# A causal mask moved from a vector add into a TensorE product, and softmax sums taken one batch later

## What was changed

The mask is copied once by ScalarE, four times side by side and with an identity matrix, into float32r tiles. For each batch TensorE first multiplies the identity with the mask into each of the four score banks, and the score products accumulate on top. VectorE takes the maxima straight from PSUM and subtracts them while reading PSUM a second time; the separate add is gone, and the banks are released by the subtraction. Sum and reciprocal of a batch move to the next turn of VectorE, in front of the normalisation.

```diff
-        causal = at(21320, L, rows=L)
+        causal, ident_r = at(21420, KD, L, rows=L, dt=F32R), at(21420 + KD * L, L, rows=L, dt=F32R)
+        causal_in = at(21320, L, rows=L)
...
             def attn1_tensor(b, prev, old, e):
                 if b is not None:
+                    pe.wait_ge(sc_read, b + 2)
+                    for r in range(4):
+                        pe.matmul(PS[0:L, r, 0:KD * L], ident_r, causal.rearrange("p c k -> p (c k)"), start=True, stop=False)
                     pe.wait_ge(qkb, b * 2 + 2)
-                    pe.wait_ge(sc_read, b + 2)
                     for c in range(KD):
                         for r in range(4):
                             rows = slice(r * DH, (r + 1) * DH)
                             last = pe.matmul(PS[0:L, r, c * L:(c + 1) * L], QB[e][rows, c, :], KB[e][rows, c, :],
-                                             start=True, stop=True)
+                                             start=False, stop=(c == KD - 1))
                     last.then_inc(sc_full, 1)
...
+            act.wait_ge(s_wd2, 48)
+            act.activation(causal, causal_in.unsqueeze(1).to_broadcast([L, KD, L]), ACT.Copy)
+            act.activation(ident_r, ident[0:L, 0:L], ACT.Copy)
...
-                    act.wait_ge(sc_dve, b * 2 + 2)
+                    act.wait_ge(sc_read, b + 3)
                     act.activation(SM[e], SM[e], ACT.Exp, scale=float(DH) ** -0.5).then_inc(sc_exp, 1)
...
-            v.wait_ge(s_wd2, 48)
...
             def attn1_vector(b, prev, old, e):
                 if b is not None:
                     v.wait_ge(sc_full, b + 1)
-                    v.tensor_tensor(SM[e].rearrange("p (r c) k -> p r c k", r=4),
-                                    PS[0:L, 0:4, 0:4 * L].rearrange("p r (c k) -> p r c k", c=4),
-                                    causal.unsqueeze(1).unsqueeze(1).to_broadcast([L, 4, 4, L]), ALU.add)\
-                        .then_inc(sc_read, 1)
-                    v.wait_ge(sc_read, b + 3)
-                    v.reduce_max(S1[e][:, 0, :], SM[e], AX).then_inc(sc_dve, 1)
-                    v.wait_ge(sc_dve, b * 2 + 1)
-                    v.tensor_tensor(SM[e], SM[e], S1[e][:, 0, :].unsqueeze(2).to_broadcast([L, H1, L]), ALU.subtract)\
-                        .then_inc(sc_dve, 1)
+                    scores = PS[0:L, 0:4, 0:4 * L].rearrange("p r (c k) -> p r c k", c=4)
+                    top = S1[e][:, 0, :].rearrange("p (r c) -> p r c", r=4)
+                    v.tensor_reduce(top, scores, AX, ALU.max).then_inc(sc_dve, 1)
+                    v.wait_ge(sc_dve, b + 1)
+                    v.tensor_tensor(SM[e].rearrange("p (r c) k -> p r c k", r=4), scores,
+                                    top.unsqueeze(3).to_broadcast([L, 4, 4, L]), ALU.subtract).then_inc(sc_read, 1)
                 if prev is not None:
+                    v.wait_ge(sc_exp, prev + 1)
+                    v.reduce_sum(S1[1 - e][:, 1, :], SM[1 - e], AX).then_inc(ri_ready, 1)
+                    v.wait_ge(ri_ready, prev * 2 + 1)
+                    v.reciprocal(S1[1 - e][:, 2, :], S1[1 - e][:, 1, :]).then_inc(ri_ready, 1)
+                    v.wait_ge(ri_ready, prev * 2 + 2)
                     v.wait_ge(pv_full, prev + 1)
...
-                if b is not None:
-                    v.wait_ge(sc_exp, b + 1)
-                    v.reduce_sum(S1[e][:, 1, :], SM[e], AX).then_inc(ri_ready, 1)
-                    v.wait_ge(ri_ready, b * 2 + 1)
-                    v.reciprocal(S1[e][:, 2, :], S1[e][:, 1, :]).then_inc(ri_ready, 1)
-                    v.wait_ge(ri_ready, b * 2 + 2)
```

More of the change, by code:

```diff
@@ L632, in _ @@
                 sp.dma_start(dst, src.rearrange("(k p) o -> p k o", p=P)).then_inc(s_wd2, 16)
-            sp.dma_start(causal, mask_d).then_inc(s_wd2, 16)
+            sp.dma_start(causal_in, mask_d).then_inc(s_wd2, 16)
             def load_values(b, e):
```

## The program it belongs to

```python
# 16 heads of 32; q, k, v are (B, T, H, Dh); rotary embedding is applied to q and k
scores = jnp.einsum('bhqd,bhkd->bhqk', q, k) * scale
causal = jnp.triu(jnp.ones((T, T), dtype=bool), k=1)
scores = jnp.where(causal[None, None], -jnp.inf, scores)
attn = jax.nn.softmax(scores, axis=-1).astype(v.dtype)
out = jnp.einsum('bhqk,bhkd->bhqd', attn, v)
return out.transpose(0, 2, 1, 3).reshape(B, T, C) @ Wo.T
```

## Where the time went without the edit

| What | Value |
|---|---|
| Median of 3 runs | 2240.95 us (2240.21 to 2244.8) |
| Profiled execution, its own time | 2242.42 us, span 2240.8 us |
| PE busy over the span | 2014.1 us (90%) |
| DVE busy over the span | 1523.7 us (68%) |
| ACT busy over the span | 897.1 us (40%) |
| Self attention, first scores to last transposed output | 1449.25 to 1543.28 us |

### Its profile

The page is one execution under the profiler, slowest core; times in us unless marked ns, Lnnn a source line. Parts: engine busy times, 40 slices in busy tenths (PEclk is TensorE's granted clock), DMA queues, the critical chain, the costliest instruction groups (busy, mean ns, idle before and its releaser), DMA issues.

```text
span 2240.8 us, 27519 instructions
## 1 busy us (share of the span) xinstructions
PE 2014.1 (90%) x9777; PEld 1353.1 (60%) x9777; DVE 1523.7 (68%) x2085; ACT 897.1 (40%) x1434; POOL 91.3 (4%) x134
## 2 busy tenths in 40 slices
PE   5899999899999879899999998899799999969986
PEld 2444444455666559777777784386488885534443
DVE  2799999777676743799999933273477771156674
ACT  2544344322112123688888821131266662011221
POOL 0000000011110101100000020000000000000000
PEclk9999999999999979999999999957899999989998
DMA  5566665462323312899999930000675520300000
GB/s 194 173 206 195 194 186 182 108 247 88 126 83 100 115 58 72 302 360 360 361 358 360 356 121 0 1 0 1 216 229 163 185 94 1 155 0 5 10 5 11
DMA packets 122973, 334.91 MB, mean 149 GB/s; under 512 B 31960, under 2 KB 61388, under 8 KB 105356
## 3 DMA queue, kind: packets, MB, share of 16 engines
q1 hardware_dynamic: 114540, 309.98, 40.2%
q0 software_dynamic: 8352, 23.87, 3.2%
HBM read 270.88 MB, written 62.92 MB: 149 GB/s over the span
## 4 chain that ended last, share of the span: by engine, by line
PE 67%; DVE 15%; issue 11%; ACT 5%; DMA 2%; POOL 1%; SPq 0%; DVEq 0%; ACTq 0%
PE PS L1144 6%; PE PS L906 6%; PE PS L815 5%; PE PS L826 4%; PE PS L929 3%; PE PS L1161 3%; PE PS L1037 3%; PE PS L910 3%; DVE ARENA L1665 3%; DVE ARENA L1649 2%; PE PS L960 2%; PE PS L1116 2%; PE PS L1123 2%; PE PS L1005 2%; PE PS L1049 2%
## 5 line engine op out<-in xcount | busy, mean ns | idle before, releaser
L1849 DVE TENSOR_TENSOR SPLIT<-REST,SPLIT 128x1024 fp32r<-128x1024 f32 x244 | 295.2, 1224 | 31.8 <-ACT SPLIT L1301 20.4
L1301 ACT ACTIVATE SPLIT<-REST 128x1024 fp32r<-128x1024 f32 x244 | 256.3, 1060 | 59.9 <-PE PS L933 37.4
L906 PE MATMUL PS<-SPLIT 128*128 128x512 f32 x640 | 172.4, 391 | 1.5 <-issue 1.5
L1433 ACT ACTIVATE SQ<-PS,ARENA 100x722 f32<-100x722 f32 x128 | 110.5, 864 | 70.3 <-DVE ARENA L2046 70.0
L2046 DVE TENSOR_REDUCE ARENA<-PS 100x1 f32<-100x722 f32 x128 | 115.9, 905 | 32.0 <-PE PS L1037 31.3
L906 PEld LDWEIGHTS PS<-SPLIT 128*128 128x128 f32 x640 | 121.0, 189 | 27.0 <-issue 1.8
L1144 PE MATMUL PS<-ARENA 128*128 128x512 f32 (+1 forms) x336 | 135.6, 564 | 0.7 <-ACT ARENA L1491 0.7
L1037 PE MATMUL PS<-SPLIT 128*100 128x362 f32 x512 | 119.9, 358 | 17.0 <-ACT SQ L1433 8.3
L768 PE MATMUL PS<-ARENA,ident 128*128 128x400 f32 x256 | 104.2, 531 | 31.4 <-DVE ARENA L1665 31.3
L749 PE MATMUL PS<-ARENA 128*128 128x512 f32 (+1 forms) x288 | 131.1, 594 | 0.0
L745 PE MATMUL PS<-ARENA 128*128 128x361 f32 x384 | 129.4, 477 | 0.0
(11 more groups left out here) (293 smaller groups left out, 3647.3 us busy)
## 6 DMA issues: line engine op xcount, KB each, us to landing
REST<-in_wcr SPq DMA_DIRECT2D x120, 1024.0 KB, 5.6
ARENA<-bc_rows SPq DMA_DIRECT2D x32, 800.0 KB, 5.6
split_keys<-SPLIT SPq DMA_DIRECT2D x256, 90.2 KB, 3.4
SPLIT<-split_keys SPq DMA_DIRECT2D x8, 2888.0 KB, 10.2
ARENA<-in_ctxT SPq DMA_DIRECT2D x16, 1083.0 KB, 10.3
ARENA<-values SPq DMA_DIRECT2D x8, 1280.0 KB
values<-SQ SPq DMA_DIRECT2D x35, 256.0 KB, 4.2
ARENA<-in_wf POOLq DMA_DIRECT2D x33, 256.0 KB, 3.3
```

The source lines that it names most:

```text
L906: pe.matmul(PS[:, 2 * fh + w, :], XBK[e][part][:, n, :], CHW[slot][:, w, :], start=(n == 0 and part == 0), stop=False)
L1301: act.activation(CHW[c % 4].rearrange("p j o -> p (j o)"), CR[slot][:, c % 2 * CW:(c % 2 + 1) * CW], ACT.Copy).then_inc(ck_high, 1)
L1849: v.tensor_tensor(CLW[c % 4].rearrange("p j o -> p (j o)"), CR[slot][:, c % 2 * CW:(c % 2 + 1) * CW], CHW[c % 4].rearrange("p j o -> p (j ...
```

## A guess before measuring

The prediction took TensorE to bound this stage. Mask products (+7 us) and filling (+0.8 - 1.8 us) sum to +6 us, nearly cancelled by 5 to 6 us from a higher clock: 2240 us, range 2228 to 2250 us.

## Measured

About level: a run takes 0.42% more time than it did.

| | Before | After |
|---|---|---|
| Median of 5 runs | 2241.13 us (2240.21 to 2244.8) | 2251.36 us (2250.67 to 2252.33) |
| Ratio, 95% interval | | 1.0042 (1.0030 to 1.0053) |
| Span of the profiled execution | 2240.8 us | 2249.7 us |
| Self attention, first products on the score banks to start of the last turned output | 93.10 us | 100.99 us |

The change makes the kernel 10.2 us slower. In the profiles, 7.9 us of the 8.9 us of longer span lie in the stage that was changed. A "set" is the four mask products of one batch, one for each score bank. The profiled execution of the kernel before took 2242.42 us, 1.3 us above its median, and so the spans differ by 8.9 us where the medians differ by 10.2 us.

The account below looks back on a forecast made before the run.

Parts of the forecast that it names:

- TensorE as the limit: In the self attention stage TensorE limits, busy 10.77 of 11.5 us a batch; VectorE's removed 1.82 us add sits mostly in slack.
- The price of the products: Mask products on TensorE: 0.84 to 1.7 us a batch; six batches after the filling at about 1.2 us, 7 us lost.
- The filling of the pipeline: At the stage's start: about 1.8 us gained once by the shorter vector chain, about 0.8 us lost to two batches' masks.
- The clock: In the stage, dense mask products lift three or four half-clock batches to the mixed clock, giving back about 5 to 6 us.
- The sum: Stage total: 7 + 0.8 - 1.8 = +6 us at unchanged clock, nearly cancelled by 5 to 6 us from the clock.
- rival with the clock at half throughout: Stage stays at half clock, masks cost 1.7 us in six batches, kernel 2250 us; chance of slower by over 0.2%: 0.30.

## Afterwards

### Why the prediction was wrong

The prediction was no change that matters: 2240 us, within 2228 to 2250 us. Measured were 2251.36 us, 0.42% slower (0.30 to 0.53%).

**The main cause.** The mask products are serial time on TensorE, which limits this stage, and a higher granted clock gave back only 2.1 us of it. "Stage" is the time from the first product on the score banks to the start of the last turned output, 93.10 us before and 100.99 us after. With the mask products left out, and all else of the change kept, the kernel took 2240.89 us and the stage 91.06 us; with them, and the sums in their old place, 2250.83 us and 101.31 us. The difference of 9.9 us in the kernel is about that of 10.3 us in the stage. Moving only the sums left the kernel at 2241.52 us, beside 2241.71 us before.

**TensorE as the limit: right.** Before, TensorE was busy 10.83 us of a turn (its work from one batch's scores to the next) of 11.52 us, VectorE 8.14 us. Taking the 1.82 us mask add off VectorE shortened no turn once the pipeline was full: at half clock a turn without any mask took 11.52 us, as before.

**The price of the products: mechanism right, size too small.** The prediction put the six sets of four mask products that follow the filling at 1.2 us each, 7 us, with a mixed clock in mind. They were all at half clock and took 1.56 to 1.57 us each, 9.4 us. They come right after the value products, and by then the clock was down again, even in turns with a mean clock of 0.65. In the kernel with every set made twice, the second set added 2.90 - 1.56 = 1.34 us, so the first costs 0.22 us more than one that follows it. After the mask products the first weight load of the scores sat idle 0.51 us in the trace; that this is the reason was not tried. The page "TensorE: Matmul & The Clock Gate" of the Trainium skill (section "Back-to-back issue gap") gives N / 1.2 ns between products at the low clock; by it, four of 400 columns are an estimate of 1.33 us. The second set agrees with it, the first does not.

**The filling of the pipeline: the sign was wrong.** This is the time from the first product on the score banks to the first transpose of probabilities. Expected were 1.8 us gained by the shorter vector chain and 0.8 us lost to the first two sets. The gain is real: without the mask products the filling took 6.37 us against 8.26 us before, 1.89 us less. But the change also lets the subtraction, not the first vector pass, release the score banks, so the second batch's masks and scores no longer ran while VectorE worked. They stood in front of the transposes, at half clock; the two first sets cost 8.85 - 6.37 = 2.48 us, and the filling became 0.6 us longer than before.

**The clock: the step that failed.** The prediction let the dense products raise the granted clock in three or four turns and give back 5 to 6 us, which cancelled their cost. The single set gave back 2.1 us: of the six turns after the first, three were at 0.50 before and three at 0.66 to 0.67; after, three were at 0.50 and three at 0.65. What came back lies mostly in the first value products, 3.79 us after and 5.54 us before; without the mask products they took 5.54 us too, so the rise came with the mask products. The direction exists, though: with every set made twice, three turns were at 0.79 to 0.83, the rest of TensorE's work became 12.6 us shorter than before, and the kernel took 2250.77 us, about the same as with one set. The page "TensorE: Matmul & The Clock Gate" of the Trainium skill (section "Part 1: The HAM clock gate") says that the low clock is the default and that activity releases it. These traces agree in direction, up to 0.83 with two sets against 0.50 to 0.65 with one, but a TensorE that was busy 10.83 us of 11.52 us stayed at 0.50. Why two sets lift the clock through three turns and one set does not stays open: no run isolated it.

**The sum.** In the stage: +9.4 us for six sets, +0.6 us for the filling, -2.1 us by the clock, which is the 7.9 us between 93.10 and 100.99 us. The prediction's terms were +7, -1.0 and -5 to -6 us. So its sum was some 7.4 us short here: about 3.4 us by the clock, 2.4 us by the price and 1.6 us by the filling. Its rival with the clock at half throughout, 2250 us, came close partly by luck: three of the six turns were at 0.65 and not at half clock, a set cost 1.56 us and not 1.7 us, and the filling became longer and not shorter. The other 1.0 us of the profiles' 8.9 us lies outside the stage, 1.8 us less ahead of it and 2.8 us more behind it. The kernel without mask products shows nearly the same two (2.1 us less, 2.4 us more), so the mask products do not make them. The kernel with the sets twice has the same code ahead of the stage and starts it at 1449.14 us, as before (1449.25 us). Part of the time behind the stage is the granted clock in a later stretch of 77 us, 0.88 against 0.93 before; what sets it there was not tried.

### What to carry to other kernels

Moving work onto TensorE pays only where TensorE waits; here it was busy 94% of a turn, and four products that replaced a 1.82 us pass in VectorE's slack cost 1.56 us of critical time. When a vector pass goes away, look at which instruction now releases the PSUM banks: here the later release made the second batch's mask products and scores run after VectorE's chain and in front of the transposes. Whether another order on TensorE would have hidden them was not run. Price a new product at the clock of the very place it will stand in, read from the rows there, and don't book a rise of the clock as a gain before a run shows it.

### What the runs showed of the hardware that was not expected

- TensorE can be busy all but 0.7 us of a turn and stay at half clock: 10.83 us of 11.52 us at a granted clock of 0.50. With eight mask products of 400 columns in a turn in place of four, three of six turns came to 0.79 to 0.83, the others to 0.62 to 0.67.
- A vector pass over 100x1600 float32 took 1824 ns from PSUM, as a subtraction and as a maximum; before, from SBUF, the two took 1825 and 1820 ns. Having the scores in SBUF saved these two passes nothing.
- Accumulating onto the mask did not slow the score products: 16 of them took 0.96 us at the full clock and 1.67 us at half, with and without it.
